# Expert tiles of 128 and of 64 rows in place of 128-row ones alone, in the second layer's mixture of experts

**Trace summary.** The page is one execution under the profiler, slowest core; times in us unless marked ns, Lnnn a source line. Parts: engine busy times, 40 slices in busy tenths (PEclk is TensorE's granted clock), DMA queues, the critical chain, the costliest instruction groups (busy, mean ns, idle before and its releaser), DMA issues.

```text
span 369.6 us, 11492 instructions
## 1 busy us (share of the span) xinstructions
PE 320.2 (87%) x4020; PEld 277.7 (75%) x4020; DVE 232.0 (63%) x711; ACT 179.9 (49%) x515; POOL 152.4 (41%) x203
## 2 busy tenths in 40 slices
PE   0777899999999899989797879999999999999800
PEld 0456677878999778767574479999999999999700
DVE  5657678784112789989868768766664444344416
ACT  1536366467555664656658533333334444444304
POOL 9130675010000788602302374455558876533320
PEclk9999899999999999999969899999999999999955
DMA  7990112200761111011033278787888998997056
GB/s 213 350 328 14 37 46 85 70 2 12 214 174 40 37 37 40 9 60 59 3 115 108 79 236 289 222 270 227 238 261 290 281 284 276 282 279 247 22 141 214
DMA packets 36664, 57.23 MB, mean 155 GB/s; under 512 B 4320, under 2 KB 15904, under 8 KB 36608
## 3 DMA queue, kind: packets, MB, share of 16 engines
q1 hardware_dynamic: 31840, 46.14, 40.4%
q0 software_dynamic: 4192, 9.31, 7.9%
q10 hardware_dynamic: 576, 1.05, 0.9%
HBM read 46.59 MB, written 9.90 MB: 153 GB/s over the span
## 4 chain that ended last, share of the span: by engine, by line
PE 68%; DVE 13%; ACT 6%; issue 6%; DMA 4%; POOL 1%; SPq 1%; DVEq 0%; ACTq 0%; POOLq 0%
PE bank L1298 18%; PE bank L1280 9%; PE bank L1307 4%; PE bank L1004 4%; PE bank L1084 4%; PE bank L1070 4%; PE bank L977 3%; DVE rmax L1505 2%; PE bank L1027 2%; DMA cb<-in_cb 2%; DVE shared L1509 2%; PE bank L992 2%; PE bank L1253 1%; DVE rden L1709 1%; PE bank L924 1%
## 5 line engine op out<-in xcount | busy, mean ns | idle before, releaser
L1298 PE MATMUL bank<-kf,shared 128*128 128x128 f32 x624 | 76.0, 275 | 0.0
L1298 PEld LDWEIGHTS bank<-kf,shared 128*128 128x128 f32 x624 | 73.3, 192 | 0.4
L543 POOL DMA_INDIRECT y_rows<-rows,to x39 | 39.0, 999 | 50.4 <-DVE rows L1762 49.5
L829 ACT ACTIVATE we<-bank,bcol 128x128 f32<-128x128 f32 x78 | 24.7, 364 | 53.9 <-PE bank L1298 53.8
L1754 DVE SCALAR_TENSOR_TENSOR we<-bank,bcol,we 128x128 f32<-128x128 f32 x78 | 23.7, 346 | 40.0 <-ACT we L829 40.0
L537 POOL DMA_INDIRECT rows<-xn_rows,from x39 | 38.1, 976 | 18.8 <-issue 11.9
L1280 PE MATMUL bank<-xtT,shared 128*128 128x128 f32 x312 | 41.4, 276 | 0.8 <-ACT xtT L797 0.6
L1280 PEld LDWEIGHTS bank<-xtT,shared 128*128 128x128 f32 x312 | 38.0, 192 | 1.5 <-ACT xtT L797 0.8
L1505 DVE TENSOR_REDUCE rmax<-bank 128x8 f32<-128x512 f32 (+2 forms) x48 | 30.1, 628 | 13.9 <-PE bank L977 11.1
L814 ACT ACTIVATE kexp<-bank,bcol 128x128 f32<-128x128 f32 x78 | 24.5, 364 | 29.0 <-PE bank L1280 28.9
L1733 DVE SCALAR_TENSOR_TENSOR kf<-bank,bcol,kexp 128x128 f32<-128x128 f32 x78 | 24.0, 347 | 21.8 <-ACT kexp L814 20.6
(11 more groups left out here) (249 smaller groups left out, 635.1 us busy)
## 6 DMA issues: line engine op xcount, KB each, us to landing
shared<-in_w1s SPq DMA_DIRECT2D x39, 512.0 KB
shared<-in_w1s SPq DMA_DIRECT2D x39, 256.0 KB, 4.1
we<-in_we SPq DMA_DIRECT2D x8, 514.0 KB, 3.6
xn_rows<-xn SPq DMA_DIRECT2D x8, 256.0 KB, 2.4
x<-in_x SPq DMA_DIRECT2D x4, 256.0 KB, 3.5
xs_rows<-kf POOLq DMA_DIRECT2D x4, 256.0 KB, 7.9
y_rows<-kf POOLq DMA_DIRECT2D x4, 256.0 KB, 10.6
w1s<-in_w1s SPq DMA_DIRECT2D x2, 512.0 KB, 15.4
```

The costliest lines, as they stand in the source:

```text
L543: pool.indirect_dma_start(out=y1_rows, in_=ysb[:, i % 4, :], in_offset=None, out_offset=bass.IndirectOffsetOnAxis(ap=to1[:, i:i + 1].bitca ...
L829: last = act.activation(sil2[:, (k - 1) % 2, a, :], bank[(1, 3)[(k - 1) % 2]][:, P * a:P * a + P], ACT.Silu, bias=bias(e, 4 + a))
L1298: mm = pe.matmul(bank[(1, 3)[(k - 1) % 2]][:, P * f:P * f + P], wglb[:, (k - 1) % 4, a, P * f:P * f + P], zT2[:, (k - 1) % 2, a, :], start ...
```

**Starting point.**

| | before |
|---|---|
| time, median of 3 (us) | 368.15 |
| span of the profiled execution (us) | 369.6 |
| TensorE busy, matrix products (us, share) | 320.2, 87% |
| VectorE, ScalarE, GpSimd busy (us) | 232.0, 179.9, 152.4 |
| TensorE busy from 300 to 320 us | 20.00 of 20 |
| granted clock, 220 to 340 us | 1.00 |
| DMA share from 300 to 320 us, and rate | 0.89, 282 GB/s |
| hardware queue q1: moved, share of 16 engines | 46.14 MB, 40.4% |

**Computes.**

```python
def _L1_ffn_ref(x, Wgate, bgate, W1, b1, W2, b2, Wg, bg, Wl, bl, W3, b3):
    E, H, F, K = (8, 128, 256, 2)
    gout = x @ Wgate + bgate
    topv, topi = jax.lax.top_k(gout, K)
    topw = jax.nn.softmax(topv, axis=-1)
    combine = jnp.sum(jax.nn.one_hot(topi, E) * topw[..., None], axis=-2)
    x1 = jnp.einsum('bsh,ehf->bsef', x, W1) + b1
    x2 = jnp.einsum('bsh,ehf->bsef', x, W2) + b2
    z = x1 * x2
    g = jnp.einsum('bsef,efg->bseg', z, Wg) + bg
    o = g * jax.nn.sigmoid(g) * (jnp.einsum('bsef,efg->bseg', z, Wl) + bl)
    y = jnp.einsum('bsef,efh->bseh', o, W3) + b3
    return jnp.einsum('bse,bseh->bsh', combine, y)
```

**Change tried.** Each expert gets its full 128-row tiles, and for the rest, if it is at most 64 rows, a tile of 64 rows; what is more than that is a full tile. There are 32 full tiles and 7 small ones. Small tiles go two to a unit, side by side in the 128 columns of one buffer, after every eight full tiles, and the seventh alone at the end: 36 units, 39 loads of weights. For a 64-row tile each first and gate product is cut into four products of 32 output columns each. The full and small tiles' experts are found on GpSimd in place of VectorE; VectorE works out the slots for both kinds. Where small tiles run over, or full ones do, an expert's rest moves to the other kind (`full_end`, `moved`).

```diff
-J1 = 2 * N // P + E - 1
+JF = 2 * N // P
+HALF = P // 2
+NMINI = E - 1
+J1 = JF + (NMINI + 1) // 2
...
+    units = []
+    for j in range(JF):
+        units.append((j, [(0, P, j)]))
+        if j % 8 == 7 and j // 8 < NMINI // 2:
+            units.append((JF + j // 8, halves(j // 8)))
+    units.append((J1 - 1, halves(NMINI // 2)))
+    return units
...
+LOADS = [(n, part) for n, (_, parts) in enumerate(UNITS) for part in range(len(parts))]
...
# SyncE: one load of weights for each tile
+            for n, (k, part_) in enumerate(LOADS):
+                e = expert_of(UNITS[k][1][part_][2])
...
+                if n >= 4:
+                    sp.wait_ge(t_h, LOADS[n - 4][0] + 1)
+                sp.dma_start(w12b[:, n % 4, :], ...).then_inc(s_w12[n % 4], 16)
+                if n >= 4:
+                    sp.wait_ge(t_g, LOADS[n - 4][0] + 1)
+                sp.dma_start(wglb[:, n % 4, :, 0:2 * F1], ...).then_inc(s_wgl[n % 4], 16)
...
# GpSimd: after the seventh of eight additions of keys
+            def unit_experts():
+                own = Steps(pool, pool_own)
+                pool.wait_ge(s_ends, 1)
+                pool.wait_ge(s_cf, 16)
+                own.mark(pool.tensor_scalar(passed[:, 0, :], ends[:, 0, 0:E - 1], c("unit_full", 1), None, ALU.is_le))
+                own(pool.tensor_scalar(extra[:], full_end[:], 2.0, -63.0, ALU.mult, ALU.add))
...
+                pool.tensor_copy(te[:], in_full[:]).then_inc(s_te, 1)
...
# TensorE
+            def cover(to, weights_, columns, width, start=True, stop=True):
+
+                groups_ = [(0, P)] if width == P else [(32 * g, 32 * g + 32) for g in range(4)]
+                for lo_, hi_ in groups_:
+                    mm = pe.matmul(to[lo_:hi_], weights_[:, lo_:hi_], columns, start=start, stop=stop)
+                return mm
...
+                    for part_, (at, width, _) in enumerate(UNITS[k][1]):
+                        n = LOADS.index((k, part_))
+                        for f in range(4):
+                            mm = cover(bank[(0, 2)[k % 2]][:, P * f + at:P * f + at + width], w12b[:, n % 4, P * f:P * f + P], xtT[:, k % 2, at:at + width], width)
...
+                        for f in range(4):
+                            for a in range(2):
+                                mm = cover(bank[(1, 3)[(k - 1) % 2]][:, P * f + at:P * f + at + width], wglb[:, n % 4, a, P * f:P * f + P],
+                                           zT2[:, (k - 1) % 2, a, at:at + width], width, start=(a == 0), stop=(a == 1))
...
+                    for at, width, j in UNITS[k - 2][1]:
                         for a in range(2):
+                            mm = pe.matmul(bank[5][0:width, 2 * at:2 * at + P], oT2[:, (k - 2) % 2, a, at:at + width], weights(expert_of(j), P * a, P),
+                                           start=(a == 0), stop=(a == 1))
...
# VectorE: slots
-            tt(over[:], bank[7][:, P:P + E].unsqueeze(2).broadcast_to([P, E, 16]), c("thresholds", 16).unsqueeze(1).broadcast_to([P, E, 16]), ALU.is_gt)
-            reduce(tiles[:], over[:], ALU.add)
-            own(dve.tensor_tensor_scan(tiles_end[:], c("thresholds_one", E), tiles[:], 0.0, ALU.mult, ALU.add))
-            tt(base[:], tiles_end[:], tiles[:], ALU.subtract)
-            stt(pos[:], base[:].unsqueeze(2).broadcast_to([P, E, T]), float(P), bank[7][:, 0:P].rearrange("p (e t) -> p e t", t=T), ALU.mult, ALU.add)
+            tt(over[:].rearrange("p e s k -> p e (s k)"), bank[7][:, P:P + E].unsqueeze(2).broadcast_to([P, E, 32]),
+               c("thresholds", 32).unsqueeze(1).broadcast_to([P, E, 32]), ALU.is_gt)
+            reduce(tiles[:].rearrange("p s e -> p e s"), over[:], ALU.add)
+            tt(tiles[:, 1, :], tiles[:, 1, :], tiles[:, 0, :], ALU.subtract)
+            own(dve.tensor_tensor_scan(ends[:].rearrange("p s e -> p (s e)"), c("reset_two", 2 * E), tiles[:].rearrange("p s e -> p (s e)"), 0.0, ALU.mult, ALU.add))
+            own.mark(dve.tensor_scalar(full_end[:], ends[:, 0, E - 1:E], -0.5, JF - 0.5, ALU.add, ALU.max))
+            own.mark(dve.tensor_tensor(base[:], full_e, tiles[:, 0, :], ALU.subtract))
+            own.mark(dve.tensor_scalar(minus_end[:], full_e, -2.0, None, ALU.mult))
+            own(dve.scalar_tensor_tensor(mini_end[:], mini_e, float(E), mini_e, ALU.is_lt, ALU.mult))
+            dve.sem_inc(s_ends, 1)
+            own.mark(dve.scalar_tensor_tensor(pos[:], over_et(base[:]), float(P), bank[7][:, 0:P].rearrange("p (e t) -> p e t", t=T), ALU.mult, ALU.add))
+            tt(moved[:], mini_end[:], minus_end[:], ALU.add)
+            own.mark(dve.scalar_tensor_tensor(after[:], over_et(minus_end[:]), float(HALF), pos[:], ALU.mult, ALU.add))
+            stt(moved[:], full_end[:].broadcast_to([P, E]), 2.0, moved[:], ALU.mult, ALU.add)
+            stt(shift_pos[:], after[:], 0.0, over_et(moved[:]), ALU.is_ge, ALU.mult)
+            stt(pos[:], shift_pos[:], float(HALF), pos[:], ALU.mult, ALU.add)
             tt(placed[:], ohs[:], pos[:].rearrange("p e t -> p t e").unsqueeze(1).broadcast_to([P, 2, T, E]), ALU.mult)
-            ts(passed[:], tiles_end[:, 0:E - 1], c("part", 1), ALU.is_le)
-            reduce(te_f[:], passed[:], ALU.add)
-            dve.tensor_copy(te[:], te_f[:]).then_inc(s_te, 1)
             reduce(slot[:], placed[:], ALU.add)
```

More of the change, by code:

```diff
@@ L65, with unit_table, halves @@
 FFN0_AFTER = 3
+def unit_table():
+    def halves(k):
+        return [(HALF * h, HALF, JF + 2 * k + h) for h in range(2) if 2 * k + h < NMINI]
+    units = []
[5 more added lines that the diff above has]
+    return units
+UNITS = unit_table()
+LOADS = [(n, part) for n, (_, parts) in enumerate(UNITS) for part in range(len(parts))]
 NWE = 3
@@ L80 @@
 for name, width in (("ident", 128), ("heads", 128), ("heads_hgd", 128), ("mine", 4), ("mine_u", 2), ("gk_head", 8), ("rep8", 8), ("rep4", 4), ("rep2", 2), ("later", 64), ("head", P // 8), ("iota_e", 8), ("iota_j", J1),
-                    ("trash0", J0), ("trash1", J1), ("reset", 128), ("thresholds", 16), ("thresholds_one", E), ("row_high", 1), ("row_low", T), ("part", 1)):
+                    ("trash0", J0), ("trash1", J1), ("reset", 128), ("thresholds", 32), ("reset_two", 2 * E), ("row_high", 1), ("row_low", T), ("part", 1), ("unit_full", 1), ("unit_mini", 1)):
     CF[name] = at
@@ L112, in constants @@
     f["reset"] = np.broadcast_to(np.arange(P) % T != 0, (P, P))
-    f["thresholds"] = np.broadcast_to(P * np.arange(16), (P, 16))
-    f["thresholds_one"] = np.ones((P, E))
+    f["thresholds"] = np.broadcast_to(np.concatenate([HALF + P * np.arange(16), P * np.arange(16)]), (P, 32))
+    f["reset_two"] = np.broadcast_to(np.arange(2 * E) != E, (P, 2 * E))
+    u = np.arange(P)[:, None]
+    f["unit_full"] = np.where(u < JF, u, JF + (u - JF) // 2)
+    f["unit_mini"] = np.where(u < JF, -1, u - JF)
     n = np.arange(2 * T)[None]
@@ L149, in wait, with expert_of, rows_of @@
         self.eng.wait_ge(self.sem, self.base + (self.n - back))
-def tile_turns(eng, step):
-    for i in range(J1 + 4):
-        step(0, i, True)
 def expert_reader(eng, te):
     loaded = {}
[L163 to L167, removed]
-    return expert_of
+    def expert_of(j):
+        if j not in loaded:
+            loaded[j] = eng.value_load(te[j:j + 1, 0:1], min_val=0, max_val=E - 1)
+        return loaded[j]
+    return expert_of
+def rows_of(k):
+    return sum(width for _, width, _ in UNITS[k][1])
 def program(nc, ins, out):
@@ L214, in program @@
         held = sb("held", [P, 2 * T, 2, J1], BF16)
-        cnt, tiles, tiles_end, base = (sb("e_" + n, [P, E]) for n in ("cnt", "tiles", "end", "base"))
-        over = sb("over", [P, E, 16])
-        passed = sb("passed", [P, E - 1])
+        tiles, ends = sb("e_tiles", [P, 2, E]), sb("e_ends", [P, 2, E])
+        base, minus_end, mini_end, moved = (sb("e_" + n, [P, E]) for n in ("base", "minus_end", "mini_end", "moved"))
+        over = sb("over", [P, E, 2, 16])
+        full_end, extra = sb("full_end", [P, 1]), sb("extra", [P, 1])
+        after, shift_pos = sb("after", [P, E, T]), sb("shift_pos", [P, E, T])
+        passed, in_full = sb("passed", [P, 2, E - 1]), sb("in_full", [P, 1])
         te_f, te = sb("te_f", [P, 1]), sb("te", [P, 1], I32)
@@ L335, in program @@
         s_brow, s_b3, s_bcol = sem("bias_rows_in"), sem("b3_in"), sem("bias_columns")
-        s_te = sem("tile_experts")
+        s_te, s_ends = sem("tile_experts"), sem("expert_ends")
         s_yk = [sem(f"y1_back{i}") for i in range(4)]
@@ L400, in _ @@
             expert_of = expert_reader(sp, te)
[L402 to L407, removed]
+            for n, (k, part_) in enumerate(LOADS):
+                e = expert_of(UNITS[k][1][part_][2])
+                if n == 2:
                     for g in range(3):
                         sp.wait_ge(s_xg[g], 16)
[L410 to L418, removed]
+                if n >= 4:
+                    sp.wait_ge(t_h, LOADS[n - 4][0] + 1)
```

(156 more changed lines are left out.)

**Predicted.** The prediction took TensorE's work per tile to bound the kernel. From 368.15 us it took 9.7 for small tiles and added 1.9 for routing and 1.5 for weight waits: 361.9, say 362 us, range 357.5 to 368.5.

**After the run.** New time over old: 1.0393, so slower.

The changed kernel takes 383.56 us (median of four runs, 381.96 to 384.31) against 368.35 before: ratio 1.0393, 95% interval 1.0362 to 1.0423. It is 15.2 us slower.

What follows compares the result with a forecast made beforehand.

Steps and rivals of the forecast that it cites:

- the time follows TensorE's work per tile, unless the weight stream falls behind: From about 217 to 349 us the chain of waits is TensorE alone, a full tile every 3.24 us.
- Small tiles, 1.85 us each: On TensorE, seven 64-row tiles make 13.0 us where seven 128-row tiles took 22.7: 9.7 us saved.
- Routing, 1.9 us on VectorE's way to the slots: Before the slot map and first gather, twice the thresholds and about six more VectorE operations add 1.9 us.
- Waits for weights, 1.5 us: Eight full tiles and a pair need ten weight loads in about 29.6 us, some 29 of DMA time; 1.5 allowed.
- The rival named, 371 us: On TensorE only two column groups overlap, a small tile takes 3.2 us, nothing is saved: 371 us; chance of slower 0.13.

**Why the prediction was wrong.**

It forecast 362 us, in a range of 357.5 to 368.5, and the kernel took 383.56, 15.2 more than before.

**The step that failed: "the time follows TensorE's work per tile, unless the weight stream falls behind".** That was read from stretches in which TensorE is 100% busy, and it held for the work as it was laid out; it took the way through ScalarE and VectorE as unchanged, and the sum had no term for it. Nor was the old chain of waits TensorE alone from 217 to 349 us, as the prediction read it: it left TensorE from 241.8 to 247.0 and from 258.4 to 262.4 us for ScalarE and VectorE. The main cause of the slowdown is that the change moved the read of a tile's expert number into a register from the top of a unit, ahead of its waits, to behind them. At the top it fell, for the most part, into time in which the engine had to wait anyway. Behind the wait it lies between TensorE's first products and the products that VectorE makes of them: 2.06 us in place of 1.01. In the first 16 units the scaling of attention's queries stands behind that, and TensorE waited 10.9 us for it in place of 1.9; the end of the kernel and two pairs of small tiles lost some more, and the clock fell to its lower level at the start of the stage (granted 0.50 from 214 to 220 us; 1.00 with the reads put back). Two runs show it from both sides. With the reads put back ahead of the waits and all else of the change kept, the kernel took 368.09 us, ratio to before 0.9993. With the reads moved behind the waits in the old kernel, without a small tile, it took 380.93, ratio 1.0344. Put back on ScalarE and VectorE alone, it took 370.65, so these two carry 12.9 of the 15.5 us that come back with all three. The profile had the warning: the old chain of waits shows such a read among the tiles (0.28 us on ScalarE's sequencer at 242.07), and the wait for the scaled queries was not zero but 1.9 us, so this way had little room left.

The Trainium skill's page "TensorE: Matmul & The Clock Gate", section "Architectural detail: the array is 16× 32×32, not 1× 128×128", says of ScalarE and VectorE that their queues keep strict order. The trace agrees: the late read begins at 229.67, when the products it waits behind end at 229.66, though its value was there from 197.6 us on, when SyncE first read the table. The page "DMA: Bandwidth & Descriptors" of the Trainium skill, section "Latency and other measured facts", gives about 600 ns as the floor of a `tensor_load`; here these loads took 0.284 us on ScalarE and 0.311 on VectorE, with 0.15 to 0.19 of register work behind each, and the measurement decides.

**Small tiles, 1.85 us each (96 grouped instructions at 14 ns, the output and the turning): mis-sized.** With the reads put back a small tile cost 2.65 us in the third pair, the one without a gap, so seven at this price save 4.1 us and not 9.7. The mechanism was right: four column groups do overlap. But a grouped instruction took 18 ns and not 14, and 1 us per pair goes in the turnings and whole products next to the pair, which the sum had not. Without the groups half the columns would save nothing in a product: made whole, the products took 0.117 us per instruction, no less than with 128 columns, and the kernel 370.76 us. The Trainium skill states in "TensorE: Matmul & The Clock Gate", section "LDWEIGHTS (loading the stationary operand)", that the time of a load goes by the columns of the weights. By its formula, columns divided by 1.2, 128 columns take an estimated 107 ns; the trace agrees within a tenth.

**Routing, 1.9 us on VectorE's way to the slots: near in size, but on another way.** From VectorE's comparison of the row counts with the thresholds to the first gather it is 14.80 us against 13.49, 1.3 more. VectorE's slots came 1.2 us later, but the chain of waits ran through GpSimd, whose new steps for the experts (192.54 to 197.58 us) stand ahead of an addition that TensorE needs; the prediction had no term for them.

**Waits for weights, 1.5 us: none.** With the reads put back, the DMA share was 0.92 at 296 GB/s from 280 to 300 us (0.91 at 281 before), and the profile shows no wait of TensorE for weights.

**The rival named, 371 us, by the two passes of a column group holding up the next group (28 ns a start): not what happened.** The groups ran at 18 ns a start, and the slowdown was there without a small tile.

With the reads put back the terms add up: 6.3 us of forecast gain, less 5.6 for seven small tiles of 2.65, less 1.9 for two gaps of open cause in TensorE's work at the first two pairs (1.33 and 0.54 us, in the one profiled execution), plus 0.6 for the routing and 1.5 for the weights, leaves 0.9; measured 0.3, with an interval of 1.2 to either side. So the small tiles with their routing are worth about nothing here.

**What to carry to other kernels.**

A register read placed behind a wait is on the path of whatever the wait releases, at 0.4 to 0.5 us each here; read at the top of the step, ahead of the wait, it falls into time in which the engine waits anyway, and moving it there gave 15.5 us back. In a diff that rewrites a loop, look at where the scalar reads stand in each engine's stream, not only at the tensor work, and check the slack of the way through every engine before you take one engine's busy time for the time of the whole. Half the moving columns is not half the time: price a smaller product by the slower of its columns and its weight load, and the change between grouped and whole products by itself.

**What the runs showed of the hardware.**

- A product of f32 on 64 columns with 128 columns of weights took 0.117 us per instruction, one on 128 columns 0.112; in four groups of 32 columns, 18 ns per instruction.
- The first whole product after grouped ones did not have its weights loaded ahead: behind all three pairs the load and the product start together (at 250.46, 284.81 and 316.42 us), and the output's four instructions take 0.64 us in place of 0.45 on the chain (0.50 where the 64-row products are whole).
- Waits of a few microseconds at the start of the stage can cost the clock as well: TensorE was idle for 3.5 us there with the late reads and for 1.7 without. Behind that the granted clock was 0.50 in place of 1.00 (214 to 220 us), and 24 instructions took 4.71 us in place of 2.68.
